# Unread products in TensorE's waits ahead of attention, eight images' loads moved into the loop, and the last expert's rows in another buffer

## The chip, the cores and the metric

One Trainium2 chip, one core of it. The metric is the device time of one execution in microseconds; the time given is the median of three.

## The reference, cut to what matters

The kernel computes one block of a vision tower on 16 images of 256 tokens with 256 features.

```python
h = tok(...)                                   # a state-space kernel: [16 images, 256, 256]
h = h + attention(layernorm(h))                # 16 heads of 16, q, k, v and output products
h = h + ffn(layernorm(h))                      # a shared MLP and 16 experts, top 2
# ffn: logits -> softmax -> top_k(2); every expert takes at most C = ceil(1.25 * 2 * 4096 / 16) = 640 rows
#   expert_outputs = (silu(x @ wg) * (x @ wu)) @ wd        # [E, 640, 256]
#   return x + shared_mlp(x) + sum over the two experts of gate * expert_outputs
```

All is float32. A product of two float32 tiles is made of three products of rounded halves (high·high, low·high, high·low), so each image's q, k and v need 12 products each of 128x256.

## The kernel before

The engines run programs of their own, written out by hand, and meet at semaphores. There are three stages, with a barrier of all engines between them: `make_tokens`, `attend`, `experts`.

**Attention.** `attend` works image by image. Its steps for one image are: statistics (VectorE), the normalized rows `xn`, four transposes on TensorE (`x_transposed`), the high half on ScalarE and the low half on VectorE (`xt`, line 910), 24 products for q and k (`first_q`, `first_k`) and 12 for v (`first_v`), halves of q and k again (`raw`), and then SyncE's DMAs that stack these halves (`stack`, line 598; 12 DMAs of 128 KB an image, 3 of image 0's from ScalarE's queue). The scores are made twice: once with queries on the partitions (line 1110), from which VectorE takes row maxima (line 926), and once turned (line 1114), from which ScalarE takes the exponentials. The maxima are ten pairs of heads ahead of the exponentials (`AHEAD`), so before the loop over images (`for c in LOOPS`) TensorE makes the scores of ten pairs (`pairs`), eight of image 0 and two of image 1. A pair is two groups of two products in two banks; the next pair needs the maxima of the one before out of its bank. The loop's iteration c runs eight steps i, with image c's turned scores, image c+3's products and the older images' output.

SyncE's queue ahead of the loop: loads of images 0 to 7 (`load`, line 611, from `h_scratch`), the constant rows (line 637), the stacks of image 0, the loads of images 8 to 15 (`h_loaded[2]` and `[3]`, four DMAs of 512 KB), the stacks of image 1, the row maxima of image 0 (`max_rows`, line 628) and half of image 2's stacks. The statistics of image 8 are taken in iteration 3, those of image 12 in iteration 7.

**Experts.** `experts` runs 25 units: four of the shared MLP (4, 4, 4 and 2 tiles of 128 rows), 16 experts, five of the shared MLP again. A unit is `gate_up` (line 1720) and, one unit later, `down` (line 1751). ScalarE scales an expert's rows by their gates out of PSUM into `yb` (`rows_out`, line 1820), five tiles in three groups, and GpSimd adds them to `sum_scratch` in HBM by indirect DMAs (`send`, line 2005), five an expert. All experts use the same `yb`, so `rows_out` of expert n waits until the sends of n-1 have landed (`sent`). The last expert's `down` and `rows_out` stand inside the next unit, behind its first gate and up products. `down` has two banks, so its third group waits for ScalarE's copy of the first. When the last send has landed, SyncE loads the sums back (`z_in`, line 2036, eight DMAs of 512 KB), VectorE adds them to `h_tok` in steps between its other work (`add_z`, line 1905), and SyncE stores the output.

`xg` holds the gathered rows of two experts, `xg[:, n % 2]`, with 260 columns a row, of which 256 are features.

Of the kernel before, what the change touches and what calls it, by code (L numbers as in the profile page):

```python
# [14 lines left out]
ALU = mybir.AluOpType  # L15
# [443 lines left out]
def attend(nc, h_dram, weights, ident, bank_all, psum, h_tok, y_t, y_dram, wide_r, raw, router, shared_w):  # L459
# [30 lines left out]
    def real(n):  # L490
        return 0 <= n < C
# [10 lines left out]
    with ExitStack() as ctx:  # L502
# [100 lines left out]
        @block.sync  # L603
        def _(sp):
            h_v = h_dram.rearrange("(t p) c d -> p t c d", p=P)
            n = C // 4

            def load(c0, c1, done):

                for t in range(QT):  # L610
                    sp.dma_start(h_tok[:, QT * c0:QT * c1].rearrange("p (c t) d -> p t c d", t=QT)[:, t],
                                 h_v[:, t, c0:c1]).then_inc(done, 16)

            def stack(n, s):

                if s == 0:
                    for done in (q_hi, q_lo, k_hi, k_lo):
                        sp.wait_ge(done, 2 * n + 2)
                need(sp, s2_ps, 2 * (NP * (n - NB) + (6, 8)[s]))
                if (n, s) != (0, 0):  # L620
                    stack_half(sp, n, s, 0)
                stack_half(sp, n, s, 1)

            def max_rows(n, f):

                sp.wait_ge(m_copied, 2 * n + f + 1)
                for s in range(2):
                    sp.dma_start(qs(n)[64 * s + K1:64 * s + K2, 4 * f:4 * f + 4].bitcast(F32),
                                 mp[8 * s:8 * s + 8, f].bitcast(F32)).then_inc(mrow[n % 2][f], 16)

            load(0, 1, h_first)
            load(1, n, h_loaded[0])
            load(n, 2 * n, h_loaded[1])
            sp.wait_ge(pool_const, 3)
            for b in range(NB):
                for s in range(2):
                    sp.dma_start(ks(b)[64 * s + K1:64 * s + K2].rearrange("p h (a s) -> p (h a) s", s=64).bitcast(F32),
                                 minus[:].unsqueeze(1).to_broadcast([2, NP * S // 64, 64])).then_inc(k_ones, 16)
            stack(0, 0)
            stack(0, 1)  # L640
            load(2 * n, 3 * n, h_loaded[2])
            load(3 * n, C, h_loaded[3])
            stack(1, 0)
            stack(1, 1)
            max_rows(0, 0)
            stack(2, 0)

            for c in LOOPS:
                if real(c):
                    max_rows(c, 1)  # L650
                if real(c + 2):
                    stack(c + 2, 1)
                if real(c + 1):
                    max_rows(c + 1, 0)
                u = c - 2
                if real(u):
                    sp.wait_ge(y_ready, u + 1)
                    sp.dma_start(y_dram[bass.ts(u, S), 0:D].rearrange("(t p) d -> p t d", p=P),
                                 y[:]).then_inc(router.y_stored, 16)
                for k, at in enumerate(ROUTE):  # L660
                    if at["gates"][0] + 1 == c:
                        router.store_gates(sp, y_dram, k)
                if real(c + 3):
                    stack(c + 3, 0)
                if c == C - 1:
                    sp.wait_ge(stk[0][0], stacked(C - 2))
                    sp.wait_ge(stk[0][1], stacked(C - 2))
                    shared_w.load(sp, E, 0, sw_loaded)
            sp.wait_ge(router.y_stored, 16 * C)
# [399 lines left out]
        def _(pe):  # L1069
# [111 lines left out]

            def pairs(first, end):
                for p in range(first, end):
                    scores(*divmod(p - AHEAD, NP))

            x_transposed(0)
            first_q(0)
            first_k(0)
            x_transposed(1)
            first_v(0)  # L1190
            first_q(1)
            first_k(1)
            pairs(0, 2)
            first_v(1)
            x_transposed(2)
# [392 lines left out]
def experts(nc, weights, router, ident, psum, h_tok, y_t, y_dram, sum_dram, out):  # L1588
# [49 lines left out]
    with ExitStack() as ctx:  # L1638
# [30 lines left out]
        def need(eng, done, n):  # L1669
            if n > 0:  # L1670
                eng.wait_ge(done, n)

        def x_view(i, part):
            if i == 0:
                return weights.first_x()[part]
            return xt[:, i % 2, part, 0:DT * NT[i] * P].rearrange("p (t s) -> p t s", t=DT)
# [98 lines left out]
        def _(act):  # L1775
# [34 lines left out]
            def rows_out(i):  # L1810
                n = UNITS[i][1]
                for j in range(R[i]):
                    q = DN[i] + j
                    act.wait_ge(d_ps, q + 1)
                    if j == 0:
                        act.wait_ge(gated, n + 1)
                        if n:
                            act.wait_ge(sent[(n - 1) % 2], 16 * NS * ((n - 1) // 2 + 1))
                    for s in range(2 * j, min(2 * j + 2, NS)):
                        last = A_(yb[:, s], psum[DB + q % 2][:, (s % 2) * D:(s % 2 + 1) * D], ACT.Copy,  # L1820
                                  scale=router.best[:, n % 2, s:s + 1])
                    last.then_inc(yb_ready, 1)

# [166 lines left out]
        def _(pool):  # L1990
# [9 lines left out]
            def send(n):  # L2000
                if n:
                    pool.wait_ge(sent[(n - 1) % 2], 16 * NS * ((n - 1) // 2 + 1))
                for s in range(NS):
                    pool.wait_ge(yb_ready, R[unit_of(n)] * n + s // 2 + 1)
                    G.indirect_dma_start(sum_dram,  # L2005
                                         bass.IndirectOffsetOnAxis(ap=sum_row[:, NS * n + s:NS * n + s + 1], axis=0),
                                         yb[:, s], None, compute_op=ALU.add).then_inc(sent[n % 2], 16)

            for w in range(router.LISTED, router.BY_POOL):
                need(pool, router.list_ps, w - 1 if w > router.LISTED + 1 else 0)  # L2010
# [101 lines left out]
```

## Time and profile before

| | |
|---|---|
| median of three runs | 913.78 us (913.48 to 915.11) |
| the profiled execution | 913.92 us, of which the span of the trace is 912.2 us |
| TensorE busy | 800.3 us, 88% of the span |
| VectorE, ScalarE, GpSimd busy | 627.2, 459.2, 509.1 us |
| attention stage | about 115 to 514 us of the span |
| experts stage | from 514.6 us |

The span is that of one execution taken by the hardware profiler. The granted clock of TensorE is given as a share of 2.4 GHz: 1.00 is 2.4 GHz and 0.50 is 1.2 GHz. In a row of a window, its length is followed by the busy time of PE (TensorE's products), PEld (its weight loads), DVE (VectorE), ACT (ScalarE) and POOL (GpSimd), each with its number of instructions, then TensorE's granted clock, the mean busy share of the 16 DMA engines and what they moved in GB/s. In a row in order of time, the start and the duration come first, and the idle time before it, with what ended it, last. SPq is SyncE's issue of DMAs. A busy TensorE is not one at its peak, since the same product takes about twice as long at 0.50.

### The profile page before, as it was taken

The page shows a single profiled execution, that of the slowest core. Times are in us where ns is not written, and L with a number is a line of the kernel's source. Part 1 is how long each engine was busy: PE and PEld are TensorE (multiplying, and loading weights), DVE is VectorE, ACT ScalarE, POOL GpSimd, SP SyncE. Part 2 cuts the span into 40 slices and gives each one's busy share as a digit, 9 for nine tenths or more (in the row PEclk, how much of TensorE's full clock was granted, in tenths as well). Part 3 has the DMA queues.
Part 4 walks back from the last instruction along what each step waited for, and adds up shares of the span by engine and source line. Part 5 has one row for each costly group of instructions (what it writes and reads, how often), then busy time and mean ns, then how long its engine had stood idle before and what let it go on. Part 6 is the DMA issues. An engine that isn't in the chain of part 4 may idle for free. (4 is left out here: it accounts for less than half of the span.)

```text
span 912.2 us, 19462 instructions
## 1 busy us (share of the span) xinstructions
PE 800.3 (88%) x7195; PEld 692.9 (76%) x7195; DVE 627.2 (69%) x1345; ACT 459.2 (50%) x973; POOL 509.1 (56%) x650
## 2 busy tenths in 40 slices
PE   3246447999999999999898899999999999999898
PEld 3245446677777677777565778999999999999687
DVE  6999545788888989888753695664564564663276
ACT  4111121577766666666654233565665665664332
POOL 1999232335454446665455754367777777755500
PEclk9565777799999999999986699999999999999999
DMA  9222269765676566656302301356676666653482
GB/s 308 91 68 52 66 142 181 97 91 85 103 100 100 85 100 89 90 84 84 50 15 68 110 2 50 93 136 149 124 156 148 125 159 144 124 113 38 56 270 93
DMA packets 107524, 96.69 MB, mean 106 GB/s; under 512 B 30024, under 2 KB 104616, under 8 KB 107432
## 3 DMA queue, kind: packets, MB, share of 16 engines
q1 hardware_dynamic: 91640, 73.92, 38.8%
q0 software_dynamic: 15360, 21.15, 13.7%
q8 instruction: 58, 0.95, 0.5%
q10 hardware_dynamic: 432, 0.39, 0.2%
q14 instruction: 34, 0.28, 0.1%
HBM read 40.99 MB, written 28.65 MB: 76 GB/s over the span
## 5 line engine op out<-in xcount | busy, mean ns | idle before, releaser
L1720 PE MATMUL bank<-xt,split 128*128 128x320 f32 (+4 forms) x1440 | 237.4, 322 | 2.8 <-DVE xt L1863 1.4
L1720 PEld LDWEIGHTS bank<-xt,split 128*128 128x128 f32 (+1 forms) x1440 | 215.8, 179 | 14.8 <-issue 3.7
L926 DVE TENSOR_REDUCE mx<-bank 128x2 f32<-128x512 f32 x256 | 164.6, 685 | 41.2 <-PE bank L1110 40.7
L1949 DVE TENSOR_TENSOR hf<-bank,sg 128x320 f32<-128x320 f32 (+5 forms) x123 | 63.6, 517 | 149.5 <-ACT sg L1841 147.7
L856 ACT ACTIVATE pr<-bank 128x512 f32<-128x512 f32 x256 | 139.6, 598 | 40.5 <-PE bank L1114 39.4
L2005 POOL DMA_INDIRECT sum_scratch<-yb,sum_row x80 | 127.3, 1591 | 55.8 <-ACT yb L1820 36.6
L1751 PE MATMUL bank<-split,hid 128*128 128x256 f32 (+1 forms) x1008 | 125.6, 283 | 3.5 <-ACT yb L1820 3.5
L1751 PEld LDWEIGHTS bank<-split,hid 128*128 128x128 f32 (+1 forms) x1008 | 122.0, 189 | 4.2 <-ACT yb L1820 3.7
L1841 ACT ACTIVATE sg<-bank 128x320 f32<-128x320 f32 (+5 forms) x123 | 56.7, 461 | 131.6 <-PE bank L1720 125.0
L1996 POOL DMA_INDIRECT xg<-y_scratch,sum_row x80 | 86.3, 1079 | 55.5 <-issue 19.8
L1110 PE MATMUL bank<-split 48*128 48x256 f32 x512 | 103.1, 316 | 15.3 <-DVE mx L926 9.7
L1110 PEld LDWEIGHTS bank<-split 48*128 48x128 f32 x512 | 72.2, 191 | 43.1 <-DVE mx L926 17.4
L1114 PE MATMUL bank<-split 50*128 50x256 f32 x512 | 102.9, 317 | 1.6 <-ACT pr L856 1.6
L352 PE MATMUL bank<-w_pow,g_all 64*64 64x64 f32 x1024 | 39.5, 343 | 50.4 <-DVEq L278 50.4
L352 PEld LDWEIGHTS bank<-w_pow,g_all 64*64 64x64 f32 x1024 | 38.5, 247 | 51.5 <-issue 51.5
L1114 PEld LDWEIGHTS bank<-split 50*128 50x128 f32 x512 | 72.3, 192 | 4.6 <-ACT pr L856 3.4
L1130 PE MATMUL bank<-pr,va 128*32 128x256 f32 x1024 | 72.0, 401 | 0.1
L690 POOL TENSOR_TENSOR vare<-mv,eps 128x2 f32<-128x2 f32 x32 | 6.3, 195 | 117.9 <-DVE mv L893 117.9
L1875 DVE TENSOR_TENSOR hid<-hf,hid 128x320 fp32r<-128x320 f32 (+5 forms) x123 | 63.7, 518 | 2.9 <-ACT hid L1794 0.3
L1794 ACT ACTIVATE hid<-hf 128x320 fp32r<-128x320 f32 (+5 forms) x123 | 60.1, 488 | 10.5 <-DVE hf L1949 10.5
L1075 PE MATMUL bank<-xt,wqk 128*128 128x256 f32 x360 | 54.0, 304 | 2.9 <-DVE xt L910 2.1
L1820 ACT ACTIVATE yb<-bank,best 128x256 f32<-128x256 f32 x80 | 34.4, 473 | 40.1 <-PE bank L1751 33.9
(219 smaller groups left out, 1336.0 us busy)
## 6 DMA issues: line engine op xcount, KB each, us to landing
split<-raw SPq DMA_DIRECT2D x189, 128.0 KB, 4.8
raw<-in_L_ffn_w_gate_dram SPq DMA_DIRECT2D x16, 352.0 KB, 3.7
raw<-in_L_ffn_w_up_dram SPq DMA_DIRECT2D x16, 352.0 KB, 4.2
sum_scratch<-zero SPq DMA_DIRECT2D x1, 4736.0 KB, 17.4
h_scratch<-h_out SPq DMA_DIRECT2D x32, 128.0 KB, 2.7
y_scratch<-y SPq DMA_DIRECT2D x16, 256.0 KB, 3.0
raw<-in_L_ffn_w_down_dram SPq DMA_DIRECT2D x16, 256.0 KB, 4.7
out_dram<-h_tok SPq DMA_DIRECT2D x7, 512.0 KB, 2.9
```

What stands on the lines that cost most here:

```text
L352: last = nc.tensor.matmul(psum[2 * b + s][64 * j:64 * j + 64, q * LB:(q + 1) * LB], g_all[h, r, :, :, g * GP + 2 * q + j].rearrange("p c a ...
L856: A_(pr[:, 2 * (i % 4) + k].rearrange("p t s -> p (t s)"), psum[S2B + k], ACT.Exp, scale=SCALE).then_inc(p_ready, 1)
L926: nc.vector.tensor_reduce(mx[:, :, 2 * j + k], psum[S1B + k].rearrange("p (t s) -> p t s", t=QT), AX.X, ALU.max).then_inc(s1_max, 1)
L1110: last1 = mm(psum[S1B + k][:, q * S:(q + 1) * S], qs(n1)[r, h1 + k, q * P:(q + 1) * P], ks(n1)[r, h1 + k], start=True, stop=True)
L1114: last2 = mm(psum[S2B + k][:, q * S:(q + 1) * S], ks(c)[r, h2 + k, q * P:(q + 1) * P], qs(c)[r, h2 + k], start=True, stop=True)
L1130: last = mm(psum[POB][32 * j:32 * j + 32, (g % 2) * S:(g % 2 + 1) * S], va[:, n % NV, kt, 17 * h:17 * h + 32], pr[:, h % 8, kt], start=(kt ...
L1720: last = mm(psum[bank + q % 2][0:FW[f], 0:cw], gu[:, l, dt, g, f * P:f * P + FW[f]], x_view(i, r)[:, dt, c0:c0 + cw], start=(m == 0), stop ...
L1751: last = mm(psum[DB + q % 2][:, (s % 2) * D:(s % 2 + 1) * D], hid[0:FW[f], i % 2, l, f, s * P:(s + 1) * P], dn[0:FW[f], r, f], start=(m == ...
L1875: TT(hid[0:FW[f], i % 2, 1, f, c0:c0 + cw], hf[0:FW[f], q % 2, 0:cw], hid[0:FW[f], i % 2, 0, f, c0:c0 + cw].bitcast(F32), ALU.subtract).th ...
L1949: TT(hf[0:FW[f], q % 2, 0:cw], psum[UB + q % 2][0:FW[f], 0:cw], sg[0:FW[f], q % 2, 0:cw], ALU.mult).then_inc(hf_ready, 1)
L1996: G.indirect_dma_start(xg[:, n % 2, s], None, y_dram, bass.IndirectOffsetOnAxis(ap=sum_row[:, NS * n + s:NS * n + s + 1], axis=0)).then_in ...
L2005: G.indirect_dma_start(sum_dram, bass.IndirectOffsetOnAxis(ap=sum_row[:, NS * n + s:NS * n + s + 1], axis=0), yb[:, s], None, compute_op=A ...
```

## The change

- `busy(n)` puts n products of a 128x128 tile of `wqk` with 512 columns of `wv` on TensorE, into bank 1, which nobody reads there. 19 stand ahead of image 0's transposes, 8 behind them, 8 ahead of image 1's q, 10 behind its k, and 3 ahead of each of the ten pairs of scores: 75 in all. They wait for nothing.
- The loads of images 8 to 11 and 12 to 15 move from SyncE's queue ahead of the loop to the start of the loop's iterations 1 and 4.
- The last expert's rows go to `xg[:, 0]` in place of `yb`, and `rows_out` of it no longer waits for `sent`.

```diff
@@ attend, SyncE
-            load(2 * n, 3 * n, h_loaded[2])
-            load(3 * n, C, h_loaded[3])
             stack(1, 0)
             stack(1, 1)
             max_rows(0, 0)
             stack(2, 0)
             for c in LOOPS:
+                if c in (1, 4):
+                    load((2 + c // 4) * n, (3 + c // 4) * n, h_loaded[2 + c // 4])
@@ attend, TensorE
             def pairs(first, end):
                 for p in range(first, end):
+                    busy(3)
                     scores(*divmod(p - AHEAD, NP))
+            def busy(n):
+                for _ in range(n):
+                    mm(psum[S2B + 1], wqk[:, 0, 0, 0].rearrange("p r h -> p (r h)"),
+                       wv[:, 0].rearrange("p t n -> p (t n)"), start=True, stop=True)
+            busy(19)
             x_transposed(0)
+            busy(8)
             first_q(0)
             first_k(0)
             x_transposed(1)
             first_v(0)
+            busy(8)
             first_q(1)
             first_k(1)
+            busy(10)
             pairs(0, 2)
@@ experts
+        def out_rows(n, s):
+            return yb[:, s] if n < E - 1 else xg[:, (E - 2) % 2, s, 0:D]
@@ rows_out, ScalarE
-                        if n:
+                        if 0 < n < E - 1:
                             act.wait_ge(sent[(n - 1) % 2], 16 * NS * ((n - 1) // 2 + 1))
-                        last = A_(yb[:, s], psum[DB + q % 2]..., ACT.Copy,
+                        last = A_(out_rows(n, s), psum[DB + q % 2]..., ACT.Copy,
@@ send, GpSimd
-                                         yb[:, s], None, compute_op=ALU.add).then_inc(sent[n % 2], 16)
+                                         out_rows(n, s), None, compute_op=ALU.add).then_inc(sent[n % 2], 16)
```

TensorE's program from the start of attention on, before. Line 1082 is a transpose group, 1075 q, k or v products, 1110 scores.

```order
9 L1082 MATMUL bank<-ident,xn 128x128 x4
10 L1075 MATMUL bank<-xt,wqk 128x256 x24
11 L1082 MATMUL bank<-ident,xn 128x128 x4
12 L1075 MATMUL bank<-wv,xt 128x256 x12
13 L1075 MATMUL bank<-ot,wqk 128x256 x24
14 L1110 MATMUL bank<-split 128x256 x8
```

The same place in the changed kernel, where line 1190 is the unread product.

```order
9 L1190 MATMUL bank<-wv,wqk 128x512 x19
10 L1082 MATMUL bank<-ident,xn 128x128 x4
11 L1190 MATMUL bank<-wv,wqk 128x512 x8
12 L1075 MATMUL bank<-xt,wqk 128x256 x24
13 L1082 MATMUL bank<-ident,xn 128x128 x4
14 L1075 MATMUL bank<-wv,xt 128x256 x12
15 L1190 MATMUL bank<-wv,wqk 128x512 x8
16 L1075 MATMUL bank<-ot,wqk 128x256 x24
17 L1190 MATMUL bank<-wv,wqk 128x512 x13
18 L1110 MATMUL bank<-split 128x256 x4
19 L1190 MATMUL bank<-wv,wqk 128x512 x3
20 L1110 MATMUL bank<-split 128x256 x4
```

The order of the work itself stays; products stand in front of five kinds of waits, and none has a wait of its own.

ScalarE's program where the last expert's rows leave PSUM, before. The row at 920 is the sigmoid product of the first shared unit behind the experts.

```order
920 L1841 ACTIVATE sg<-bank 128x512 [waits hf_ready,gu_ps]
921 L1820 ACTIVATE yb<-bank,best 128x256 [waits sent0,gated,d_ps]
922 L1820 ACTIVATE yb<-bank,best 128x256
923 L1820 ACTIVATE yb<-bank,best 128x256 [waits d_ps]
924 L1820 ACTIVATE yb<-bank,best 128x256
925 L1820 ACTIVATE yb<-bank,best 128x256 [waits d_ps]
```

And in the changed kernel:

```order
920 L1855 ACTIVATE sg<-bank 128x512 [waits hf_ready,gu_ps]
921 L1834 ACTIVATE xg<-bank,best 128x256 [waits gated,d_ps]
922 L1834 ACTIVATE xg<-bank,best 128x256
923 L1834 ACTIVATE xg<-bank,best 128x256 [waits d_ps]
924 L1834 ACTIVATE xg<-bank,best 128x256
925 L1834 ACTIVATE xg<-bank,best 128x256 [waits d_ps]
```

The first of the five copies loses its wait for the sends of the expert before; nothing else moves.

## Rows read from the trace of the kernel before

**Rows 1.** Windows ahead of and in attention's loop: busy time of each engine, clock, DMA.

```profile
115.50:121.00 5.50, 0.01 (x1) 0.02 (x1) 1.74 (x6) 0.00 (x0) 3.37 (x7) 0.50 0.75 218
121.00:127.80 6.80, 5.30 (x24) 4.93 (x25) 3.66 (x8) 1.44 (x3) 2.55 (x4) 0.50 0.50 149
...
158.60:161.90 3.30, 2.34 (x12) 1.55 (x12) 2.79 (x5) 0.51 (x1) 0.27 (x2) 1.00 1.16 120
162.00:172.10 10.10, 9.55 (x48) 7.41 (x46) 6.64 (x11) 4.15 (x8) 6.50 (x19) 0.50 0.70 90
172.40:215.00 42.60, 41.87 (x455) 30.11 (x453) 35.60 (x74) 31.07 (x65) 15.86 (x40) 1.00 0.70 93
```

**Rows 2.** TensorE in order of time, start of attention to the loop.

```profile
120.98 1.12 PE L1082 MATMUL bank<-ident,xn 128*128 128x128 f32 x4 [10.65 <-DVE xn L961]
123.60 4.95 PE L1075 MATMUL bank<-xt,wqk 128*128 128x256 f32 x24 [1.50 <-DVE xt L910]
...
132.09 3.11 PE L1075 MATMUL bank<-ot,wqk 128*128 128x256 f32 x24 [1.68 <-ACT ot L795]
137.63 0.89 PE L1110 MATMUL bank<-split 48*128 48x256 f32 x4 [2.44 <-DMA split<-raw]
...
155.55 2.93 PE L1075 MATMUL bank<-wv,xt 128*128 128x256 f32 x12
...
164.10 0.55 PE L1110 MATMUL bank<-split 48*128 48x256 f32 x1 [0.28 <-DVE mx L926]
```

**Rows 3.** ScalarE and VectorE in the same stretch.

```profile
130.67 0.60 ACT L795 ACTIVATE ot<-bank 128x512 fp32r<-128x512 f32 x1 [1.23 <-issue]
158.99 3.99 DVE L926 TENSOR_REDUCE mx<-bank 128x2 f32<-128x512 f32 x6 [1.63 <-PE bank L1110]
```

**Rows 4.** TensorE, first steps of the loop's iterations 0 and 1.

```profile
172.14 0.39 PE L1110 MATMUL bank<-split 48*128 48x256 f32 x1
...
182.49 0.38 PE L1110 MATMUL bank<-split 48*128 48x256 f32 x1
...
183.15 1.07 PE L1130 MATMUL bank<-pr,va 128*32 128x256 f32 x16
...
188.89 0.38 PE L1110 MATMUL bank<-split 48*128 48x256 f32 x1
```

**Rows 5.** SyncE's queue in attention, and a window with the moved loads.

```profile
115.50 2.91 SPq L611 DMA_DIRECT2D h_tok<-h_scratch  x6
136.74 3.90 SPq L611 DMA_DIRECT2D h_tok<-h_scratch  x4
...
144.00:149.00 5.00, 3.94 (x22) 3.27 (x22) 3.17 (x5) 0.60 (x1) 0.92 (x6) 0.84 1.09 349
```

**Rows 6.** TensorE around the last expert's down products, and the clock there.

```profile
843.50 4.43 PE L1751 MATMUL bank<-split,hid 128*128 128x256 f32 x36
851.39 2.28 PE L1751 MATMUL bank<-split,hid 128*128 128x256 f32 x9 [3.47 <-ACT yb L1820]
853.47 6.33 PE L1720 MATMUL bank<-xt,split 128*128 128x512 f32 x24
...
851.40:854.50 3.10, 3.10 (x12) 2.91 (x13) 0.00 (x0) 1.15 (x3) 2.11 (x2) 0.51 0.14 9
```

**Rows 7.** From the chain that ended last: start, duration, piece.

```profile
846.70 3.70 DMA sum_scratch<-yb,sum_row
...
885.93 8.35 PE bank L1720 x36
```

**Rows 8.** GpSimd, SyncE and VectorE behind the last expert, in order of time.

```profile
852.08 1.55 POOL L2005 DMA_INDIRECT sum_scratch<-yb,sum_row  x1 [3.83 <-ACT yb L1820]
...
864.09 2.02 SPq L2036 DMA_DIRECT2D raw<-sum_scratch  x4
...
869.57 0.69 DVE L1905 TENSOR_TENSOR h_tok<-h_tok,raw 128x512 f32<-128x512 f32 x1
...
876.79 0.69 DVE L1949 TENSOR_TENSOR hf<-bank,sg 128x512 f32<-128x512 f32 x1 [2.34 <-ACT sg L1841]
```

More of the change, by code:

```diff
@@ L1816, in rows_out @@
                         act.wait_ge(gated, n + 1)
-                        if n:
+                        if 0 < n < E - 1:
                             act.wait_ge(sent[(n - 1) % 2], 16 * NS * ((n - 1) // 2 + 1))
                     for s in range(2 * j, min(2 * j + 2, NS)):
-                        last = A_(yb[:, s], psum[DB + q % 2][:, (s % 2) * D:(s % 2 + 1) * D], ACT.Copy,
+                        last = A_(out_rows(n, s), psum[DB + q % 2][:, (s % 2) * D:(s % 2 + 1) * D], ACT.Copy,
                                   scale=router.best[:, n % 2, s:s + 1])
```

## The prediction, made before the changed kernel ran

> **What bounds the kernel now.** I read the windows first, for TensorE's clock by stage, then TensorE in order of time, then the chain that ended last. TensorE sets the pace in attention's loop (41.87 of 42.60 us busy at a granted clock of 1.00, [rows 1]) and in the experts. Two places are different. From 115.5 to 164.1 us TensorE waits in turns for other engines and for DMAs: 10.65, 1.50, 1.68 and 2.44 us [rows 2]. Around these waits its clock is often at 0.50, which is 1.2 GHz: in 115.5 to 127.8, and, worst, from 162.0 to 172.1, already inside the loop, while it is 9.55 of 10.10 us busy [rows 1]. The second place is behind the last expert: 3.47 us of waiting for ScalarE's copy, and then a clock of 0.51 [rows 6]. What the reader is to see is that a wait costs twice, once as idle time and again as the slow products behind it.
>
> **What a product costs at either clock.** Twelve real products of 256 columns take 2.93 us at the low clock (155.55), half of 24 in 3.11 us at the high one (132.09), so 1.6 us [rows 2]: 1.3 us less for each such dozen. The trace has no unread product. It is bounded by neighbours: 512 columns at the high clock take 8.35/36 = 0.232 us [rows 7]; at the low clock twice a product of 256 columns, 2 x 2.93/12 = 0.49 us [rows 2].
>
> **The 19 products at the start.** The stage begins at 115.50, when SyncE issues its first load [rows 5], at a clock of 0.50 [rows 1]; the transposes could go at 120.98 [rows 2]. If the clock were high at once the 19 would take 4.4 us and end at 119.9, with no delay; if it stayed low, 9.3 us, 124.8, a delay of 3.8. In the trace, real products ran without a gap from 123.60, the clock was at 0.50 until 127.8, and the group at 132.09 was fast [rows 1, 2]. Between these ends I take a clock that rises here near 121: 11 products in 5.4 us, the other 8 in 1.9, end at 122.8, delay 1.8 us.
>
> **From there to the first scores.** Image 0's 24 products take 3.1 in place of 4.95 us, and its transposes about 0.5 less, but this is no gain of 2.3: next comes image 1's `xt` copy on ScalarE, which starts at 130.67 behind ScalarE's own three DMA issues (its idle time is "issue", [rows 3]), and these wait for VectorE's low half of q. That chain starts with image 0's copy, which is 1.3 us late (1.8, less 0.5 for the transposes), so image 1's q and k start about 1.0 late, at 133.1, and end at 136.2. Then 13 unread products, 13 x 0.232 = 3.0 us, stand before the first scores: 139.2, where they now start at 137.63 [rows 2]: 1.6 us late. The cover here was the wait of 2.44 us for the stacked halves.
>
> **From the first scores to the loop.** The real work is faster by these terms: the first two groups of scores, 0.4 (half of 0.89); image 1's v, 1.3; image 2's transposes, 0.5; image 2's k, 1.3; image 2's v, 1.3. Image 2's q gives nothing, since the transposes of the maxima behind it wait for VectorE. The sum is 1.6 - 0.4 - 0.5 - 3 x 1.3 = -3.2; VectorE's maxima, which nothing speeds up, hold back about 0.2, so the loop starts 3.0 us earlier, at 161.1 in place of 164.10 [rows 2]. The three unread products ahead of a pair are 0.70 us, a pair's scores about 0.45, together 1.15; VectorE takes 3.99/3 = 1.33 us for a pair's maxima [rows 3]. So they cost nothing at the high clock. At the low one they are 1.5 us plus 0.9 of scores, 2.4, and each pair is 1.1 us longer.
>
> **The loop's first steps.** From the first scores of iteration 0 to those of its step 3 the trace has 172.14 - 164.10 = 8.04 us at the low clock. The same steps of iteration 1 took 188.89 - 182.49 = 6.40 us at the high one, with one group of 16 value products more, 1.0 us [rows 4]: 5.4 us. With a clock that is high when the loop starts this gives 2.6 us. The upper bound is TensorE's work alone at half its time, 4.0 us less. Attention in all: 3.0 + 2.6 = 5.6 us, and since TensorE sets the loop's pace the whole stage behind it moves by as much.
>
> **The moved loads.** They moved 349 GB/s for some 6 us in the middle of the stacks [rows 5], which move 120 GB/s at a DMA share of 1.16 until 161.9 [rows 1]. Gone from there, image 1's stacks and the first row maxima land some 6 us earlier, and image 2's start sooner. The trace shows no wait for them before, as the loop began at 164.1; with a loop at 161.1 they would have been late by about 1 us, so this edit covers the first one and has no term of its own. In iterations 1 and 4 the two DMAs are 1 MB, 3.0 us at that rate, with the loop's DMA share at 0.70 [rows 1], and SyncE spends 3.90/2 = 2.0 us on the issue [rows 5], in front of a row-maxima DMA that waits for ScalarE anyway and that TensorE needs a few us later. I cost it at nothing; with the cover gone, 3.0 us each. The images are needed two and three iterations on.
>
> **The last expert.** Its first copy waits for a DMA that lands at 846.70 + 3.70 = 850.40 [rows 7], though the first group of down products was finished near 843.50 + 4.43/2 = 845.7 [rows 6]. Without the wait the third group follows the second at 847.9. That removes 3.47 us of idle time, and the low clock behind it: nine products in 4.43 x 9/36 = 1.1 in place of 2.28 us, and 24 of 512 columns in 24 x 0.232 = 5.6 in place of 6.33 us, of which I count 0.6, as groups overlap a little. Together 3.47 + 1.2 + 0.6 = 5.2 us. What is late next: GpSimd's sends of the last expert wait for the same DMA and start 0.7 us behind what frees them, as now (852.08 [rows 8] against 851.39 [rows 6]), so near 851.1, and SyncE's loads of the sums start only 0.9 us before 864.09 [rows 8], near 863.2. The first `add_z` moves from 869.57 to 864.3 [rows 8]. Its data come 3.7 to 5.5 us behind the issue (a send's landing [rows 7], and the time after which the first sum was added without a wait [rows 8]), 866.9 to 868.7. VectorE then stands 3 to 4 us. Behind it is the next `hf`, which TensorE needs only for the second group of the next unit, some 5 us later (12 products of `gate_up` and 36 of `down` in between, 2.8 and 4.4 us), and VectorE sat idle 2.34 us just there [rows 8]. So I cost it at nothing, with little to spare.
>
> **The sum.** 5.6 + 5.2 = 10.8 us. The profiled span of 912.2 becomes 901.4; with the 1.7 us around it (913.92 - 912.2) that is 903.1, and the profiled execution is 0.1 above the median, so 903.0.
>
> **Rivals.**
> 1. The clock falls again between the pairs. For it: from 158.6 to 161.9 only the scores of pairs ran, 2.34 of 3.30 us counted busy, and the clock was 1.00 in that stretch and 0.50 in the next [rows 1]. Against: with the three products a pair's 1.33 us hold 1.15 of work. If it falls, four pairs cost 1.1 each and the loop's first steps gain nothing: 5.6 - 4.4 - 2.6 = -1.4, with the last expert 3.8 in all, 910. The Trainium skill, TensorE: Matmul & The Clock Gate, section "A second HAM failure mode: psum-queue depth-cycling", says that short gaps between groups of products that cycle through banks can make the clock go up and down. By that rule these pairs would be the case for it, and the trace agrees for pairs without filling: 0.50 behind 158.6 to 161.9 [rows 1]; the sum by it would be this rival's 910.
> 2. Attention gives nothing, because a DMA or VectorE takes the wait over (a late row of maxima, or stacks). Only the last expert is left: 908.6. Against: VectorE was 35.60 of 42.60 us busy in the loop [rows 1], so TensorE leads.
> 3. The sums' loads hold VectorE, and this holds TensorE: 2 to 3 us of the 5.2 are lost, 905.5.
> 4. The 19 hardly delay (end before 121): 1.3 to 1.8 us better, 901.5, and with the first steps of the loop at their upper bound 900.
> 5. Slower: the clock does not rise ahead of the loop. Then 75 x 0.49 = 37 us of products stand against some 16 of waits (5.5 from 115.5, 1.5, 1.7, 2.4 and about 4.5 between the pairs), 21 us lost against 5.2, 929.6. It decides once more than some 40 of the 75 run low, since 40 x 0.26 us is the whole gain. Against: the clock did rise on dense products at 127.8.
>
> **How the numbers follow.** The main case has 0.58, its own range is 901 to 905.5. Rival 1 has 0.11, rival 2 0.09, rival 3 0.09, rival 4 0.10, rival 5 0.03. Holding main, 2, 3 and 4 gives 0.86, less their edges, about 0.8: 899.5 to 908.8. Faster by over 0.2% (1.8 us, about what a measurement of this kernel can tell from no change) 0.95, within it 0.02, slower 0.03.
>
> **What would show it.** TensorE's transposes of image 0 near 122.8 and the first scores near 139; the granted clock 1.00 from about 121 to 200; the loop's first scores at 161 and its step 3 at 166.5, against 164.1 and 172.1; no low clock and no wait between the last expert's down groups, with `xg` written from 845.7 on; then a new wait of VectorE for the sums, some 3 us, with none of TensorE behind it. The forecast is wrong if the windows between pairs fall to 0.50, if TensorE waits for row maxima at the loop's steps 0 or 4, or if the unit behind the last expert has a gap on TensorE.

## The result and the profile after

The changed kernel took **907.52 us**, median of five runs (903.17 to 913.63), against 913.78 us (913.48 to 916.35) of the kernel before on the same chip: 0.9928 of its time, 95% interval 0.9902 to 0.9954. It is faster by 6.3 us, where 10.8 were forecast, and by the interval no further than 9.0. The five times lie 10 us apart, the five of before 3 us, and each goes with its mean granted clock: 903.17 and 903.77 at 0.948 and 0.946, 912.69 and 913.63 at 0.923. The profiled execution is the 912.69. The total of this one execution therefore says little, and its trace has to be read by stage. Three runs to five can also look closer than they are: 30 runs of the kernel before on another chip lie between 909.37 and 922.34 us.

Windows of the changed kernel, with the columns of [rows 1]: parts of the way to the loop and its first steps, a stretch near the end of attention, and then the three parts of the span behind token making. These are attention up to the first output product (line 1075, `wo`), from there to the experts, and the experts.

```profile
119.70:146.80 27.10, 25.04 (x151) 20.65 (x149) 15.37 (x37) 6.12 (x13) 6.52 (x9) 1.00 0.90 142
147.00:150.20 3.20, 3.20 (x16) 3.06 (x16) 0.83 (x2) 0.59 (x2) 2.06 (x7) 0.50 1.14 119
150.40:163.90 13.50, 12.73 (x69) 8.97 (x67) 10.21 (x20) 1.73 (x5) 4.16 (x9) 1.00 0.99 106
164.00:174.20 10.20, 10.20 (x64) 7.41 (x62) 6.25 (x11) 6.06 (x12) 6.34 (x20) 0.50 0.20 48
437.10:454.10 17.00, 16.11 (x105) 10.27 (x106) 9.48 (x25) 6.44 (x12) 9.72 (x17) 0.50 0.42 65
116.15:204.29 88.14, 84.10 (x613) 63.63 (x613) 57.20 (x119) 35.96 (x75) 29.36 (x69) 0.90 0.82 119
204.29:520.05 315.76, 299.63 (x2869) 224.13 (x2867) 245.41 (x565) 194.03 (x401) 171.65 (x323) 0.93 0.52 81
520.05:910.90 390.85, 383.39 (x2712) 367.10 (x2712) 231.58 (x510) 203.15 (x433) 236.76 (x192) 0.99 0.53 121
```

The same three parts before:

```profile
115.50:203.30 87.80, 71.14 (x538) 55.57 (x538) 57.05 (x119) 36.01 (x75) 29.32 (x69) 0.79 0.84 131
203.30:514.64 311.34, 294.37 (x2869) 220.84 (x2867) 245.03 (x565) 194.06 (x401) 171.72 (x323) 0.95 0.51 78
514.64:912.20 397.56, 386.62 (x2712) 369.97 (x2712) 231.91 (x510) 203.19 (x433) 235.94 (x192) 0.99 0.52 119
```

The reader is to see three things. In the first part the clock rose from 0.79 to 0.90 and TensorE's busy time by 13 us (75 more products), but the part is no shorter, 88.1 against 87.8 us. The middle part, in which of all edits only the second moved load stands (`load` in iteration 4), is 4.4 us longer at a lower clock: it hides most of the gain of this execution. The experts are 6.7 us shorter.

TensorE in order of time, from the start of attention to the loop, to be laid beside [rows 2] (line 1190 is the unread product):

```profile
116.18 6.20 PE L1190 MATMUL bank<-wv,wqk 128*128 128x512 f32 x19 [5.21 <-PEq L67]
122.22 0.60 PE L1082 MATMUL bank<-ident,xn 128*128 128x128 f32 x4
...
132.33 3.11 PE L1075 MATMUL bank<-ot,wqk 128*128 128x256 f32 x24 [0.38 <-issue]
135.28 3.13 PE L1190 MATMUL bank<-wv,wqk 128*128 128x512 f32 x13
138.34 0.73 PE L1110 MATMUL bank<-split 48*128 48x256 f32 x4
...
144.45 0.74 PE L1110 MATMUL bank<-split 48*128 48x256 f32 x4 [0.97 <-DMA split<-raw]
...
155.09 1.68 PE L1075 MATMUL bank<-wv,xt 128*128 128x256 f32 x12
156.61 0.86 PE L1190 MATMUL bank<-wv,wqk 128*128 128x512 f32 x3
157.39 0.73 PE L1110 MATMUL bank<-split 48*128 48x256 f32 x4
158.06 0.97 PE L1190 MATMUL bank<-wv,wqk 128*128 128x512 f32 x3
158.95 0.82 PE L1110 MATMUL bank<-split 48*128 48x256 f32 x4
159.70 0.96 PE L1190 MATMUL bank<-wv,wqk 128*128 128x512 f32 x3
160.59 0.74 PE L1110 MATMUL bank<-split 48*128 48x256 f32 x4
...
162.17 0.87 PE L1110 MATMUL bank<-split 48*128 48x256 f32 x4
163.54 0.35 PE L1110 MATMUL bank<-split 48*128 48x256 f32 x1 [0.50 <-DVE mx L926]
...
171.58 0.58 PE L1110 MATMUL bank<-split 48*128 48x256 f32 x1
```

The waits of 10.65, 1.50, 1.68 and 2.44 us of [rows 2] are gone, and the clock is high from 119.7. The loop starts at 163.54, 47.4 us behind the start of the stage (116.15), where before it was 48.6 (164.10 - 115.50). From the loop's first scores to those of its step 3 it is still 8.04 us (171.58 - 163.54), since the clock fell again at 164.0. And one wait is new: the scores at 144.45, those of the third pair, wait 0.97 us for the stacks of image 0. Before, the third pair had no such wait:

```profile
144.13 1.06 PE L1110 MATMUL bank<-split 48*128 48x256 f32 x4
```

Behind the last expert, TensorE, then GpSimd, then VectorE (compare [rows 6] and [rows 8]):

```profile
847.51 5.49 PE L1765 MATMUL bank<-split,hid 128*128 128x256 f32 x45
852.84 5.74 PE L1734 MATMUL bank<-xt,split 128*128 128x512 f32 x24
859.26 8.55 PE L1734 MATMUL bank<-xt,split 128*128 128x512 f32 x36 [0.69 <-issue]
...
854.59 1.55 POOL L2019 DMA_INDIRECT sum_scratch<-xg,sum_row  x1 [2.32 <-DMA sum_scratch<-yb,sum_row]
...
870.99 0.69 DVE L1919 TENSOR_TENSOR h_tok<-h_tok,raw 128x512 f32<-128x512 f32 x1 [2.59 <-DMA raw<-sum_scratch]
```

All 45 products of the last `down` run as one group in 5.49 us, without wait and without low clock. What is left of the wait stands on GpSimd, which now waits for the landed send itself (2.32 us; before it sat idle 3.83 us behind ScalarE), and on VectorE (2.59 us for the sums). TensorE shows no gap for it but the 0.69 us that it had before (0.70).

### The profile page after: what moved, and what is told of

Read it like the earlier page. It is cut to its first block and busy times, and to the rows that moved or that the text cites. A ratio compares the mean times of both kernels' runs of the same rounds, so it can differ in the third digit from the quotient of the medians.

```text
span 910.9 us, 19612 instructions
## 1 busy us (share of the span) xinstructions
PE 816.4 (90%) x7270; PEld 702.5 (77%) x7270; DVE 627.4 (69%) x1345; ACT 459.4 (50%) x973; POOL 509.9 (56%) x650
## 5 line engine op out<-in xcount | busy, mean ns | idle before, releaser
L2019 POOL DMA_INDIRECT sum_scratch<-yb,sum_row x75 | 120.1, 1601 | 48.8 <-ACT yb L1834 30.8
L1765 PE MATMUL bank<-split,hid 128*128 128x256 f32 (+1 forms) x1008 | 123.1, 280 | 0.0
L1765 PEld LDWEIGHTS bank<-split,hid 128*128 128x128 f32 (+1 forms) x1008 | 119.9, 188 | 0.5
L1114 PE MATMUL bank<-split 50*128 50x256 f32 x512 | 105.4, 323 | 1.6 <-ACT pr L856 1.6
L1114 PEld LDWEIGHTS bank<-split 50*128 50x128 f32 x512 | 74.4, 197 | 4.6 <-ACT pr L856 3.4
L1130 PE MATMUL bank<-pr,va 128*32 128x256 f32 x1024 | 74.5, 412 | 0.1
L1075 PE MATMUL bank<-xt,wqk 128*128 128x256 f32 x360 | 51.8, 296 | 1.3 <-DVE raw L916 0.7
L1075 PEld LDWEIGHTS bank<-xt,wqk 128*128 128x128 f32 x360 | 46.3, 198 | 5.4 <-issue 2.6
```

The source lines that it names most:

```text
L1075: last = mm(out, l, r, start=(k == 0), stop=(k == len(pairs) - 1))
L1114: last2 = mm(psum[S2B + k][:, q * S:(q + 1) * S], ks(c)[r, h2 + k, q * P:(q + 1) * P], qs(c)[r, h2 + k], start=True, stop=True)
L1130: last = mm(psum[POB][32 * j:32 * j + 32, (g % 2) * S:(g % 2 + 1) * S], va[:, n % NV, kt, 17 * h:17 * h + 32], pr[:, h % 8, kt], start=(kt ...
L1765: last = mm(psum[DB + q % 2][:, (s % 2) * D:(s % 2 + 1) * D], hid[0:FW[f], i % 2, l, f, s * P:(s + 1) * P], dn[0:FW[f], r, f], start=(m == ...
L2019: G.indirect_dma_start(sum_dram, bass.IndirectOffsetOnAxis(ap=sum_row[:, NS * n + s:NS * n + s + 1], axis=0), out_rows(n, s), None, comput ...
```

## The experiments

The table has the measured times, each beside the runs of the kernel before that shared its chip (medians 916.61 us of 30 runs for the first four kernels, 914.88 of 11 for the next four, 915.17 of 18 for the last four). The stage times are those of each kernel's one profiled execution: attention from SyncE's first load to the first output product, the middle from there to the experts, and the experts; then TensorE's time at the low clock between 430 and 600 us. The ratio and its interval are worked out from all runs of both kernels; it is not the quotient of the two medians, and can differ from it by some tenths of a per cent.

| kernel | median (range) us | ratio, 95% interval | attention | middle | experts | low clock |
|---|---|---|---|---|---|---|
| before | 913.78 | 1 | 87.8 | 311.3 | 397.6 | 37.5 |
| changed | 907.52 (903.17 to 913.63) | 0.9928 [0.9902, 0.9954] | 88.1 | 315.8 | 390.9 | 51.2 |
| 1 last expert alone | 909.99 (904.97 to 912.44) | 0.9935 [0.9908, 0.9963] | 91.1 | 309.3 | 392.1 | 30.7 |
| 2 attention alone | 913.0 (911.5 to 921.86) | 0.9989 [0.9958, 1.0020] | 85.8 | 310.8 | 398.7 | 30.7 |
| 3 moved loads alone | 917.75 (909.95 to 920.41) | 1.0016 [0.9988, 1.0044] | 91.3 | 309.3 | 398.9 | 27.3 |
| 4 changed again | 907.35 (905.0 to 911.26) | 0.9909 [0.9876, 0.9942] | 87.9 | 312.6 | 392.8 | 41.0 |
| 5 loads at old place | 905.02 (903.25 to 911.72) | 0.9895 [0.9853, 0.9936] | 87.6 | 305.8 | 392.8 | 20.5 |
| 6 no fill in pairs | 907.38 (903.93 to 910.3) | 0.9896 [0.9858, 0.9934] | 91.1 | 309.3 | 392.3 | 23.9 |
| 7 constants early | 906.13 (900.43 to 908.62) | 0.9887 [0.9846, 0.9927] | 84.8 | 307.8 | 392.8 | 27.3 |
| 8 fill behind the maxima | 906.11 (905.22 to 909.42) | 0.9895 [0.9859, 0.9931] | 85.8 | 307.5 | 395.5 | 6.8 |
| 9 loads later too | 907.09 (901.67 to 910.62) | 0.9890 [0.9859, 0.9921] | 87.2 | 312.9 | 392.7 | 41.0 |
| 10 two in place of three | 904.76 (901.83 to 907.93) | 0.9878 [0.9849, 0.9908] | 85.4 | 311.4 | 392.4 | 37.5 |
| 11 two, and the late fill | 909.2 (907.39 to 913.16) | 0.9932 [0.9908, 0.9955] | 86.5 | 313.6 | 395.7 | 20.5 |
| 12 changed a third time | 906.85 (902.32 to 913.86) | 0.9924 [0.9896, 0.9952] | 86.1 | 307.5 | 392.0 | 20.5 |

All runs of the changed kernel together (25) have a median of 907.18, all of before (64) of 915.43 us: 8.2 apart.

**1, 2, 3, 4: the parts by themselves.** Kernel 1 has the edits of `out_rows` alone, kernel 2 everything but these, kernel 3 the moved loads alone, kernel 4 is the changed kernel again.

```diff
# kernel 1, against the kernel before (kernel 2 is the changed kernel without these lines)
+        def out_rows(n, s):
+            return yb[:, s] if n < E - 1 else xg[:, (E - 2) % 2, s, 0:D]
-                        if n:
+                        if 0 < n < E - 1:
# kernel 3, against the kernel before
-            load(2 * n, 3 * n, h_loaded[2])
-            load(3 * n, C, h_loaded[3])
+                if c in (1, 4):
+                    load((2 + c // 4) * n, (3 + c // 4) * n, h_loaded[2 + c // 4])
```

> The kernel before with the last edit alone: the last expert's rows in xg, without the wait for the sends. If the sum's term is right: 5.2 us less, 908.6, with no wait of TensorE between the last expert's down groups and no low clock behind it, and the five times as close together as those of the kernel before (within 3 us), since nothing ahead of the experts changes. Rival: the sums' loads hold VectorE and through it TensorE, 2 to 3 us given back, 911. If the wide spread of the changed kernel (903.2 to 913.6) comes from this edit, it shows here.

> The unread products and the moved loads, without the last expert's edit. Theory A (the gain is there but a later fall of the clock can take it back, as between 437 and 454 us in the profile of the changed kernel): times spread over some 10 us, the fastest near 908.3 (5.5 less than before), the slowest near 918. Theory B (attention's part gives nothing at all, the tail gives 5.2): all five near 913.8.

> The kernel before with the moved loads alone. Prediction's reading: no term of its own, 913.8, since the loop's start at 164 us does not wait for a DMA. Rival: the loads in the loop's iterations 1 and 4 cost up to 3.0 us each, seen as a wait of TensorE for row maxima (line 1110 at step 4 of iteration 1); 914.5 to 919.

> The changed kernel once more, for its spread. Theory A: the times spread again over some 10 us, and each run's mean granted clock goes with its time (0.923 for 913, 0.948 for 903); the profile of this run has a clock history of its own, and attention ends (the experts' first product) at 514.6 less 5 us if the clock does not fall near 437 us. Theory B: the spread was of that chip alone, and the times stay within 3 us.

The last expert alone brings 0.65% [0.37, 0.92], about 6 us of 916. The experts' part of every profile agrees: 398.7 and 398.9 us where the wait is kept, 390.9 to 392.8 in the nine profiles with the new buffer and no late fill. TensorE in kernel 2, where the wait is kept:

```profile
848.75 2.29 PE L1765 MATMUL bank<-split,hid 128*128 128x256 f32 x9 [3.50 <-ACT yb L1834]
850.84 7.62 PE L1734 MATMUL bank<-xt,split 128*128 128x512 f32 x24
```

The 24 products of `gate_up` take 7.62 us here and took 6.33 in [rows 6]: the low clock behind the wait lasted from 848.1 to 855.0, not 3.5 us but 6.9. How long it stays low behind the same wait differs from one execution to the next. The times of kernel 1 lie 7.5 us apart, not within the 3 us that were expected of it, but those of the kernel before beside it lie 13 us apart (909.37 to 922.34): the spread does not come from the change.

The attention edits alone give 0.11% [-0.20, 0.42] by the ratio, 1 us, which this comparison can't tell from nothing. Neither expectation for kernel 2 came true: eleven of the twelve times lie from 911.5 to 914.4 us and one at 921.86, and the medians are 3.6 us apart (913.0 and 916.61). By the profiles the edits give more (below). The moved loads alone bring nothing that can be told (+0.16%, -0.12 to 0.44). Kernels 2 and 3 differ by the unread products alone, and their medians by 4.8 us, though the intervals of their ratios overlap.

**5: the loads at their old place.**

```diff
+            load(2 * n, 3 * n, h_loaded[2])
+            load(3 * n, C, h_loaded[3])
             stack(1, 0)
...
-                if c in (1, 4):
-                    load((2 + c // 4) * n, (3 + c // 4) * n, h_loaded[2 + c // 4])
```

> The changed kernel with the loads of images 8 to 15 back ahead of the stacks of image 1. Theory 1 (the moved loads cost about as much in iteration 1 as they give ahead of the loop): TensorE's wait at step 4 of iteration 1 (0.5 to 0.6 us with the moved loads) is gone, but the loop's first scores wait for row maxima or stacks by 0.5 to 1.5 us; time within 1 us of the changed kernel's. Rival (the moved loads are the part that gains): 2 us or more slower than the changed kernel.

TensorE in kernel 5, the first scores of the loop:

```profile
164.35 0.38 PE L1110 MATMUL bank<-split 48*128 48x256 f32 x1 [2.36 <-DMA split<-raw]
```

The loop now waits 2.36 us for image 1's stacks (its first scores are those of image 1's third pair), and starts 49.0 us behind the start of the stage in place of 47.2 to 47.5. With the loads moved, that wait is gone. In exchange they cost 0.44 to 0.69 us at step 4 of iteration 1 (below). The total, 905.02, isn't above the changed kernel's 906.85 to 907.52, and the intervals overlap.

**6: no product between the pairs.** The other 45 stay.

```diff
 def pairs(first, end):
     for p in range(first, end):
-        busy(3)
         scores(*divmod(p - AHEAD, NP))
```

> The changed kernel without the 30 products ahead of the ten pairs, the other 45 stay. Theory 1 (at the high clock each pair behind three products takes 1.6 us where VectorE alone needs 1.33): pairs 6 to 9 come 1.3 to 1.4 us apart in stretches of high clock, but the clock is low in the pairs or behind them for 7 us or more, and the loop starts as late as with the products or up to 2 us later. Rival (the prediction's reading, that the products are free at the high clock): pairs 1.33 us apart with and without them.

Windows of kernel 6:

```profile
146.10:152.70 6.60, 6.10 (x27) 5.54 (x27) 3.27 (x6) 1.09 (x3) 3.50 (x8) 0.50 1.16 122
156.30:176.60 20.30, 19.03 (x90) 14.79 (x92) 13.09 (x24) 6.58 (x13) 7.89 (x26) 0.50 0.46 65
```

Without them the clock falls twice, and the second time it takes the loop's start and its first 10 us with it. Attention is 91.1 us, as in the kernels with no fill at all (87.8, 91.1 and 91.3). One profile of one kernel would not show this, since the clock falls differently from execution to execution, but all fourteen profiles agree. Kernel 6 and kernel 12 from 138 to 180 us:

```profile
138.00:180.00 42.00, 35.55 (x188) 27.96 (x188) 25.10 (x47) 11.14 (x24) 12.81 (x35) 0.67 0.81 93
138.00:180.00 42.00, 38.25 (x276) 27.88 (x278) 28.92 (x54) 15.29 (x32) 13.46 (x39) 1.00 0.85 99
```

The granted clock of this stretch is 0.59, 0.59, 0.67 and 0.72 in the four profiles without products between pairs (kernels 1, 3, 6 and before), and 0.84 to 1.00 in the ten with them. So it is the 30 products between pairs that hold the clock up here, and the 45 ahead of them alone do not. They hold it up better, not for certain: it stayed at 1.00 in kernels 2, 7, 8 and 12, and fell at the loop's start in the other six. The Trainium skill, TensorE: Matmul & The Clock Gate, section "A second HAM failure mode: psum-queue depth-cycling", describes a clock that goes up and down when groups of products on cycling banks have small idle times between them. The trace agrees for unfilled pairs (0.50 behind them in kernel 6) and for kernel 12, where the clock stayed at 1.00; but in the changed kernel's profile it fell at 164.0 behind filled pairs too, with TensorE 12.73 of 13.50 us busy. The times don't confirm the worth of the 30: 907.38 is like the changed kernel's.

**7: the constants of the router ahead of the maxima.** In iteration 0 GpSimd runs 13 small operations of `router.constants` from 169.50 to 171.92 in the changed kernel's trace, in front of the halves of the maxima (`ms`) that TensorE transposes. TensorE in kernel 2, whose clock is high there:

```profile
171.28 0.38 PE L1153 MATMUL bank<-ident,ms 128*16 128x128 f32 x2 [1.14 <-POOL ms L723]
...
189.34 0.35 PE L1110 MATMUL bank<-split 48*128 48x256 f32 x1 [0.59 <-issue]
```

```diff
 # attend, GpSimd
             add_bias(2)
+            router.constants(pool)
             split_max(0, 0)
...
-                if c == 0:
-                    router.constants(pool)
```

> The changed kernel with the router's constants (13 operations, 2.4 us on GpSimd) moved from the loop's iteration 0 to GpSimd's idle stretch ahead of it. Theory 1 (GpSimd takes the wait over in iteration 0): where the clock is high there, the wait of TensorE for ms ahead of step 4 (1.14 us in the profile of the attention-only kernel) is gone and the loop's start to step 4 is 1 us or more shorter. Where the clock is low there it changes nothing. In the median 0 to 1.2 us less than the changed kernel.

The wait of 1.14 us is gone, and attention takes 84.8 us, the least of all; the other stays:

```profile
188.90 0.35 PE L1109 MATMUL bank<-split 48*128 48x256 f32 x1 [0.66 <-issue]
```

**8: the same fill later on.** Near the end of attention TensorE waits for others again, and its clock falls there in every profile so far. 60 more unread products stand there.

```diff
+                    if (c, i) == (C - 2, 7):
+                        pe.wait_ge(s1_max, 2 * NP * C)
+                    if (C - 2, 7) <= (c, i) < (C, 0):
+                        busy(2, S1B + 1)
+                    if c >= C:
+                        busy({1: 4, 3: 2, 5: 4, 7: 4}.get(i, 0), S1B + 1)
```

> The changed kernel with unread products also at the end of attention's loop, in bank 7 behind the last row maxima: 2 ahead of each of nine steps, and 14 in each of the three last iterations ahead of their waits. Theory A (the spread comes from low clock between some 437 and 526 us, 31 to 51 us of it in the profiles): less low clock there and the experts' first product 3 to 8 us earlier, counted from the start of attention; median 899 to 905. Rival (TensorE is not what paces that end, others are, or the clock stays low all the same): the same time or up to 5 us slower, since the added products (60, 0.23 to 0.49 us each) lie on TensorE's path.

Window of kernel 8, the end of attention:

```profile
430.00:527.00 97.00, 86.95 (x687) 63.27 (x686) 64.48 (x178) 45.13 (x89) 64.13 (x107) 1.00 0.24 58
```

No low clock from 430 to 527, and the six times lie within 4.2 us (five of them within 1.6) where the changed kernel's lie 6 to 12 apart in its three sets of runs. But the median is 906.11, not the 899 to 905 that were expected: the middle, 307.5, is no shorter than in kernels 5, 7 and 12, since the added products take their own time (296.2 us of TensorE against 288.1 in kernel 12, same length, 307.5), and the experts are 3 us longer, with the clock low at 527.0 to 530.5 and 568.0 to 571.4.

**9, 10, 11, 12: the improvements together.** Kernel 9 is kernel 7 with the moved load behind `max_rows(c + 1, 0)` of its iteration; 10 is 9 with `busy(2)` in place of `busy(3)`; 11 is 10 with kernel 8's lines; 12 is the changed kernel.

```diff
 # attend, SyncE and TensorE of kernel 10, against kernel 7
-                if c in (1, 4):
-                    load((2 + c // 4) * n, (3 + c // 4) * n, h_loaded[2 + c // 4])
...
                 max_rows(c + 1, 0)
+                if c in (1, 4):
+                    load((2 + c // 4) * n, (3 + c // 4) * n, h_loaded[2 + c // 4])
...
-                    busy(3)
+                    busy(2)
```

> The changed kernel with the router's constants early on GpSimd and the two moved loads issued behind the row maxima of their iteration, not ahead of them. Theory 1: both waits that the change made in the loop are gone (1.1 us for ms in iteration 0, 0.5 to 0.7 us at step 4 of iteration 1); start of attention to the first output product (line 1075, wo) 84.2 us with a high clock, against 84.8 with the constants alone and 85.8 with neither. Rival: the loads only delay the next thing, a stack, and TensorE waits there instead: 84.8 again.

> The same with 2 unread products ahead of each pair in place of 3. Theory 1 (three products are more than the gap): pairs 6 to 9 are 1.35 us apart in place of 1.6, and the loop starts about 1 us earlier if the clock stays high. Rival (two do not keep the clock up): a low clock in the pairs or behind them, the loop's first steps at half speed, start of attention to the first output product 87 us or more.

> The same with the unread products at the end of attention's loop too. Theory A: next to no low clock between 430 and 520 us, the times within 4 us of one another, the median 902 to 904. Rival: as without them, since the added products cost what they save.

> The changed kernel a third time, beside the three others on one chip, to set their gains against. Theory A: a median near 907, spread over 5 us or more.

The wait at step 4 of iteration 1 is gone in 9, 10 and 11, so it was the loads in front of the row maxima. Attention in kernel 9 was expected at 84.2 us with a high clock; the clock fell at the loop's start, and it took 87.2. TensorE in kernel 10, pairs with two products:

```profile
157.20 0.74 PE L1109 MATMUL bank<-split 48*128 48x256 f32 x4
157.87 0.74 PE L1189 MATMUL bank<-wv,wqk 128*128 128x512 f32 x2
158.54 1.05 PE L1109 MATMUL bank<-split 48*128 48x256 f32 x4
159.52 0.73 PE L1189 MATMUL bank<-wv,wqk 128*128 128x512 f32 x2
160.18 0.74 PE L1109 MATMUL bank<-split 48*128 48x256 f32 x4
...
161.54 1.09 PE L1109 MATMUL bank<-split 48*128 48x256 f32 x4
```

Four starts from 157.20 to 161.54 are 1.45 us a pair, where three products make it 1.59 (157.39 to 162.17), and the loop starts 46.5 us behind the stage's start in place of 47.4. Kernel 10 has the lowest median, 904.76, 2.1 us under the changed kernel on the same chip (906.85) and 10.4 under before; with ranges that overlap, its lead over the changed kernel isn't shown. Kernel 11 did not repeat kernel 8's clock: low from 435.3 to 438.7 and 455.7 to 466.0, the middle 313.6 us, the median 909.2, where 902 to 904 were expected. The late fill is not worth having.

TensorE in kernel 12, the loop's first steps when the clock is high there:

```profile
163.44 0.35 PE L1110 MATMUL bank<-split 48*128 48x256 f32 x1 [0.48 <-DVE mx L926]
...
169.12 0.38 PE L1110 MATMUL bank<-split 48*128 48x256 f32 x1
...
171.98 0.38 PE L1153 MATMUL bank<-ident,ms 128*16 128x128 f32 x2 [1.13 <-POOL ms L723]
```

From the first scores to those of step 3 it is 5.68 us (169.12 - 163.44) here, against 8.04 in the profiles before and after: the program is the changed kernel's, the execution another.

## Why the prediction was right, and where it was wrong

The direction and the two places were right. The sum of 10.8 us was too high, and the step that failed is the attention term of 5.6. Two of its parts failed: the gain from the first scores to the loop (a DMA took part of it over, and the products between pairs had a cost), and the loop's first steps (what waited on GpSimd and in SyncE's queue was put at nothing, and in six of ten profiles the clock was low there).

**The last expert, 5.2: right.** From the last turn of the gathered rows to the end the profiles have 97.6 us before and 92.1 to 92.5 in the eleven with the new buffer, 5.3 less; against kernels 2 and 3 (98.9 and 99.0), whose clock stayed low longer behind the wait, it is 6.4 to 7.0. The new waits came where they were foretold, VectorE's at 2.59 us in place of 3 to 4, none on TensorE. Rival 3 is out.

**The 19 and 13 products: right.** Counted from the start of the stage, the transposes were forecast at 7.3 us and the first scores at 23.7. They came at 6.1 and 22.2 in the changed kernel's profile, where the clock rose early (119.7), and at 7.1 and 7.3, 23.2 and 23.4, in kernels 2 and 12. Rival 5 is out, and rival 4 came true in part.

**From the first scores to the loop: wrong.** The forecast was 4.6 us less than the 26.5 of before (21.9). Kernels 2 and 12, whose clock was high all the way, have 24.1 and 24.0; the changed kernel's profile, whose clock was low from 147.0 to 150.3, has 25.2. Most of what is missing is lost ahead of the third pair. The sum had 2.2 us up to there (0.4 for scores, 1.3 for image 1's v, 0.5 for image 2's transposes), but from the first scores to the third pair it is 6.1 us (144.45 - 138.34) against 6.5 before (144.13 - 137.63): the third pair needs the second half of image 0's stacks, and every filled kernel waits for them there, 0.86 to 1.44 us behind the three or two products. The faster work only made this wait longer, which is rival 2 for 1.8 us of the sum. In kernel 6, without products there, the wait is 2.15 us.

**The products between pairs cost nothing: wrong.** The sum put 0.70 for three products and 0.45 for the scores, together 1.15, under VectorE's 1.33. The rows have 0.97 and 0.73 to 0.82, and a pair follows the other after 1.59 us on average, so TensorE, not VectorE, sets the pace. Ahead of the fifth and the seventh pair VectorE is not awaited at all: ahead of the seventh, behind the value products at 155.09, the three stand in the way with their whole time, 0.78 us (157.39 - 156.61). The 0.45 was half of the 0.89 at 137.63 [rows 2], taken for a group at the low clock; but the clock was low only from 138.1 on, so most of that group had run high already. Groups at the low clock take 1.39 (below). From the third pair to the loop kernel 12 is 2.0 us shorter than before, where the sum had 2.4. The loop starts 47.2 to 47.5 us into the stage, not 45.6 (161.1 - 115.5): of the 3.0 us forecast, 1.2 are left against the profiled execution of before. Against all profiles without fill, 48.6, 51.1 and 50.9, it is about 2.8, because there, too, the clock is low for longer in some executions.

**The loop's first steps, 2.6: half right.** With a high clock they took 5.63 to 5.68 us against 5.4 forecast (kernels 2, 7, 8 and 12). In the profiled execution of the changed kernel and in 4, 5, 9, 10 and 11 the clock fell between 162.2 and 165.5 us and stayed low to 170.7 at the earliest, 174.2 at the latest. That is the second half of rival 1, without its first, since most pairs ran high; the steps then took 7.14 to 8.04 us, and little or nothing is gained. Where it is high, GpSimd takes 1.13 or 1.14 us of it back (kernel 7 removes that), and the moved loads 0.56 to 0.69 (0.44 and 0.49 where it is low); the prediction had cost the loads at nothing, or 3.0 each. Before, a slow TensorE came to that transpose later than GpSimd did; the prediction had not looked at what stood in GpSimd's queue.

**The sum, as measured.** In kernel 2 the parts add up: 1.4 us at the loop's start and 2.4 in its first steps, less 1.1 for GpSimd and 0.6 for the loads, are 2.1, and attention is 2.0 us shorter than before (85.8 against 87.8). The profile of before is the best of those without fill, though. Attention took 86.7 us on average in five profiles with this code (88.1, 85.8, 87.9, 85.8, 86.1; the changed kernel, 2, 4, 8, 12) and 90.1 in three with no fill (87.8, 91.1, 91.3): 3.4 us, not 5.6. Against the one profile of before alone it would be 1.1. With 5.3 for the last expert that is 8.7, beside 8.2 for all runs and 6.3 for the first five. By the times alone the attention part is 1.0 us (kernel 2, -1.8 to 3.8) or 2.4 (kernel 4 against 1, 0.9909 and 0.9935), so by the times neither its size nor its sign is shown; that there is a gain rests on the profiles, in which the ranges (85.8 to 88.1 and 87.8 to 91.3) still touch.

**What the forecast did not have: the clock elsewhere.** The middle of the span, in which only the second moved load stands (309.3 us with it in kernel 3 and without it in kernel 1), took from 305.8 to 315.8 us, and it follows the low clock in 430 to 600: 305.8 and 307.5 at 20.5 us of it, 312.6 at 41.0, 315.8 at 51.2. That is 10.0 us for 30.7, a third of a us each. It does not hold for every profile: kernel 11 has 313.6 us at 20.5, with the added products in it. The same code shows both ends (changed, 4 and 12), and the kernel before spread over 13 us in 30 runs, so the edits are not the cause, but the spread of one kernel's runs is as large as the forecast. What sets where the clock falls in an execution stays open: kernel 8 removed most of it, kernel 11 with the same lines did not.

**Open, too:** why some of the experts' units took 16.83 in place of 17.00 us in the changed kernel's profile (1.2 us over 600 to 815, the rest of its 390.9).

## What to carry to other kernels

A product that nobody reads is free only in a wait longer than itself and the real work beside it; add the two by durations from rows of the same kind, and let the engine beside it lead with a margin, or take fewer (two in place of three here). When an engine is sped up, look at the queue of each engine that was waiting behind it: the constants on GpSimd and the loads in front of the row maxima each took back 0.4 to 1.1 us. Look at the landing of the DMAs, too: work made faster ahead of the stacks' landing gave 0.4 us where 2.2 were counted. And judge a change to the clock by stages over several executions, since one profile here could be off by 10 us in a stage that was not touched.

## What was unexpected of the hardware

- The clock can fall inside a group, and the group's duration then belongs to neither level, as the 0.89 us at 137.63 [rows 2] with the clock low from 138.1. TensorE in kernel 6 shows both for a pair's four scores, 0.74 us at the high clock and 1.39 at the low one:

```profile
153.41 0.74 PE L1110 MATMUL bank<-split 48*128 48x256 f32 x4
...
164.96 1.39 PE L1110 MATMUL bank<-split 48*128 48x256 f32 x4 [0.32 <-DVE mx L926]
```

- Behind one and the same wait of 3.5 us the low clock lasted 3.5 us in one execution and 6.9 in two others (before, 851.4 to 854.9; kernel 2, 848.1 to 855.0; kernel 3, 852.7 to 859.6).
- In the same kernel the low clock between 430 and 600 us summed to 20.5, 41.0 and 51.2 us in three executions, and in the runs the time goes with the mean clock: 902.32 us at 0.947, 913.86 at 0.926.
